# Graph layer kernel: half of a unit of sums is computed earlier, its results are laid out over two blocks, and residual loads go ahead of stores

### What does this kernel compute?

```python
def reference(x, adj, sf, weight, wgt_alpha, act_alpha, act_alpha2):    # x (2048, 512), adj (2048, 2048), float32
    # layer 0: quantized weights and activations
    support = relu(matmul(x_int, w_int) * scale)
    q = round(min(support / act_alpha2, 1) * 15)
    x = layernorm(x + matmul(adj, q) * scale)
    # layer 1
    a = (adj + adj.T) * 0.5 + eye
    dinv = sum(a, axis=1) ** -0.5
    y = adj @ (dinv[:, None] * a * dinv[None, :])
    return layernorm(x + matmul(y, x))
```

### Which lines change?

Unit 1's first half (`mix(1, 0)`) stands ahead of the statistics of block 0, its second half (`mix(1, 1)`) behind them; `mix(2)` now stands ahead of the statistics of the third plain block. ScalarE's order follows. Unit 1's results go to eight contracted blocks of 128 columns each, over the columns of block 0 and block 1, instead of four blocks of 256 columns; the matmuls of the products read and write their 256 columns as two pieces of 128. The places of unit 2's and unit 3's results are exchanged accordingly, and so are the waits that protect them. SyncE issues both residual loads of a pair of blocks, then both stores.

```diff
-    FORMS = (((14, 0), (15, 0), (14, 1), (15, 1)), ((2, 0), (3, 0), (3, 1), (5, 0))) * 3
+    FORMS = (((14, 0), (3, 0), (14, 1), (15, 0)), ((2, 0), (15, 1), (3, 1), (5, 0))) * 3
...
         def t_cell(h, f, t):
             if h == 1:
-                v = (at_hi, at_lo)[t][:, J * f:J * f + J, 0:FH]
+                g, c = f // 2 * H, f % 2 * P
+                return (at_hi, at_lo)[t][:, g:g + H, c:c + P].rearrange("p (k b) c -> p k b c", b=2)
...
-            for m in range(NB - 1):
-                i = m % 2
-                if m + 2 < NB:
-                    sp.wait_ge(x5_free, m + 1)
-                    sp.dma_start(xe[:, i, :], x1_d[ROWS[m + 2]]).then_inc(ld_xe[i], 16)
-                sp.wait_ge(ln_out, NB + m + 1)
-                sp.dma_start(out_blk[ROWS[m]], x1t[:, i, :]).then_inc(st_o[i], 16)
+            for m in range(0, NB, 2):
+                for i in range(2):
+                    if m + 2 < NB:
+                        sp.wait_ge(x5_free, m + i + 1)
+                        sp.dma_start(xe[:, i, :], x1_d[ROWS[m + i + 2]]).then_inc(ld_xe[i], 16)
+                for i in range(2):
+                    if m + i < NB - 1:
+                        sp.wait_ge(ln_out, NB + m + i + 1)
+                        sp.dma_start(out_blk[ROWS[m + i]], x1t[:, i, :]).then_inc(st_o[i], 16)
...
                     if w == 1:
-                        act.wait_ge(x5_ready, 2)
+                        act.wait_ge(x5_ready, 1 if s < 2 else 2)
                     if w == 2:
-                        act.wait_ge(x5_ready, 3 if s < 2 else PLAIN)
+                        act.wait_ge(x5_ready, 3 if s < 3 else PLAIN)
...
             mix_high(0)
+            mix_high(1)
             normalise(NB)
-            mix_high(1)
             normalise(NB + 1)
+            mix_high(2)
             normalise(NB + 2)
-            mix_high(2)
             normalise(NB + 3)
...
             mix(0, 1)
+            mix(1, 0)
             moments(NB)
-            mix(1)
+            mix(1, 1)
             moments(NB + 1)
+            mix(2)
             moments(NB + 2)
-            mix(2)
             moments(NB + 3)
             mix(3)
...
+            def halves(v):
+                return v.rearrange("p (b c) -> p b c", c=P)
...
                     u = q_u if k < H else z
-                    return u[:, k, t, n * FH:(n + 1) * FH]
+                    return halves(u[:, k, t, n * FH:(n + 1) * FH])
...
                     if kp >= J:
-                        return (at_hi, at_lo)[t][:, J * f + kp - J, 0:FH]
+                        g, c = f // 2 * H + 2 * (kp - J), f % 2 * P
+                        return (at_hi, at_lo)[t][:, g:g + 2, c:c + P]
                     v = z[:, kp, t, :] if f < 2 else t_outer[:, kp, t, :]
-                    return v[:, f % 2 * FH:(f % 2 + 1) * FH]
+                    return halves(v[:, f % 2 * FH:(f % 2 + 1) * FH])
...
-                        mm = nc.tensor.matmul(ps[:, bank, n * FH:(n + 1) * FH], a[:, 2 * kp + q, m * P:(m + 1) * P],
+                        mm = nc.tensor.matmul(halves(ps[:, bank, n * FH:(n + 1) * FH]), a[:, 2 * kp + q, m * P:(m + 1) * P],
```

### What does the profiler show before the change?

One profiled execution on the slowest core, in us unless ns is written; L12 is line 12 of the kernel. 1 busy time (PEld: TensorE's weight loads), 2 busy tenths in 40 slices (PEclk: granted clock), 3 DMA queues, 4 the chain that ended last, 5 costly groups with the idle time before them and its releaser, 6 DMA issues. The chain is left out here.

```text
span 513.6 us, 7702 instructions
## 1 busy us (share of the span) xinstructions
PE 499.6 (97%) x2955; PEld 307.5 (60%) x2955; DVE 443.7 (86%) x631; ACT 223.8 (44%) x383; POOL 139.4 (27%) x187
## 2 busy tenths in 40 slices
PE   8999999999999999999999999999999999999991
PEld 7788656465554444444444444444446888888880
DVE  5898778987797889889979888989499999999975
ACT  3688767888482144334233324225044304224221
POOL 2654000545235716300000000000313333624601
PEclk9999999999999999999999999999999999999996
DMA  8910645839589843423333233303011101021023
GB/s 295 398 44 1 216 153 161 311 113 297 206 173 266 320 163 126 159 92 116 106 100 112 94 108 98 102 22 123 22 41 63 43 22 63 22 82 63 22 83 103
DMA packets 36221, 65.51 MB, mean 128 GB/s; under 512 B 11096, under 2 KB 11864, under 8 KB 36056
## 3 DMA queue, kind: packets, MB, share of 16 engines
q1 hardware_dynamic: 33792, 57.55, 35.3%
q0 software_dynamic: 2240, 7.34, 3.8%
q10 hardware_dynamic: 152, 0.13, 0.1%
HBM read 50.33 MB, written 11.53 MB: 120 GB/s over the span
## 5 line engine op out<-in xcount | busy, mean ns | idle before, releaser
L1393 PE MATMUL ps<-nat,bb 128*128 128x512 f16 x768 | 165.9, 379 | 0.0
L1393 PEld LDWEIGHTS ps<-nat,bb 128*128 128x128 f16 x768 | 75.1, 98 | 90.6
L1322 PE MATMUL ps<-q_u,at_hi 128*128 128x512 f16 x256 | 97.0, 379 | 0.0
L1322 PE MATMUL ps<-q_u,at_lo 128*128 128x512 f16 x256 | 97.0, 379 | 0.0
L609 ACT ACTIVATE bb<-sa,dk 128x512 f16<-128x512 f32 x64 | 44.0, 717 | 112.8 <-DVE sa L914 69.2
L476 POOL TENSOR_TENSOR rv<-mv,cst 128x1 f32<-128x1 f32 x15 | 13.5, 902 | 242.3 <-DVE mv L903 177.7
L930 DVE SCALAR_TENSOR_TENSOR bb<-sa,dk,bb 128x512 f16<-128x512 f32 x64 | 46.2, 748 | 19.5 <-ACT bb L609 19.2
L576 ACT ACTIVATE x1t<-lnb,rv 128x512 f32<-128x512 f32 x31 | 24.7, 808 | 62.3 <-POOL rv L483 62.3
L858 DVE SCALAR_TENSOR_TENSOR at_lo<-ps,s_a,at_hi 128x512 f16<-128x512 f32 x56 | 39.4, 745 | 9.7 <-ACT at_hi L553 9.6
L553 ACT ACTIVATE at_hi<-ps,s_a 128x512 f16<-128x512 f32 x56 | 37.9, 685 | 19.0 <-PE ps L1291 9.8
L914 DVE SCALAR_TENSOR_TENSOR sa<-at_lo,inv_a,sa 128x1024 f32<-128x1024 f16 x32 | 44.2, 1382 | 1.1
(11 more groups left out here) (172 smaller groups left out, 875.8 us busy)
## 6 DMA issues: line engine op xcount, KB each, us to landing
sa<-in_adj_dram SPq DMA_DIRECT2D x32, 512.0 KB, 3.8
nat<-in_adj_dram SPq DMA_DIRECT2D x28, 512.0 KB, 7.5
lnb<-in_x_dram SPq DMA_DIRECT2D x16, 256.0 KB, 3.8
x_scratch<-x1t POOLq DMA_DIRECT2D x16, 256.0 KB, 3.5
lnb<-x_scratch SPq DMA_DIRECT2D x16, 256.0 KB, 2.7
out_dram<-x1t SPq DMA_DIRECT2D x15, 256.0 KB, 2.1
at_hi<-in_x_dram SPq DMA_DIRECT2D x3, 1024.0 KB, 13.3
z_scratch<-bb POOLq DMA_DIRECT2D x12, 256.0 KB, 5.3
```

Of the source, the lines that this page charges most:

```text
L1322: mm = nc.tensor.matmul(ps[:, m % J, :], a[:, k, m * P:(m + 1) * P], q_sb[:, k, :], start=(k == 0 and a is at_hi), stop=(k == NB - 1 and a ...
L1393: mm = nc.tensor.matmul(ps[:, u_bank(i), :], bb[:, n % 2, a, kk, j * P:(j + 1) * P], z[:, k, t, :], start=(k == 0 and a + t == 0), stop=(k ...
```

### How long did it take before?

| what | value |
|---|---|
| time, median of 3 | 515.56 us (514.9 to 515.62) |
| profiled execution, time | 515.46 us |
| profiled execution, span | 513.6 us |
| PE busy | 499.6 us (97%) |
| DVE busy | 443.7 us (86%) |
| ACT busy | 223.8 us (44%) |
| POOL busy | 139.4 us (27%) |

### What did the forecast say?

TensorE was taken to bound the stretch, with VectorE's lateness costing only at the end, at most 5.9 us. Gains 2.4 + 1.3 + 1.5 = 5.2 us, taken from 515.56, gave 510.4 us, range 509.6 to 512.6.

### Did it help?

New time over old: 0.9891, so faster.

| | before | after |
|---|---|---|
| time, median | 514.9 us (5 runs, 514.43 to 515.62) | 509.39 us (5 runs, 509.0 to 509.86) |
| profiled span | 513.6 us | 507.4 us |
| PE busy | 499.6 us | 499.0 us |
| DVE busy | 443.7 us | 443.8 us |
| VectorE's wait ahead of block 0's statistics | 7.19 us | 0.16 us |

The kernel is faster: the ratio of the times is 0.9891, 95% interval 0.9876 to 0.9905, and the medians differ by 514.9 - 509.39 = 5.51 us. No engine does less work; VectorE arrives earlier at the end.

What follows compares the result with a forecast made beforehand.

Steps and rivals of the forecast that it cites:

- TensorE bounds the stretch, and VectorE's lateness costs only at the end.: 440 to 480 us: TensorE busy all 40.00 us, VectorE 39.58; VectorE runs behind without holding TensorE up.
- The moved half, 6.8 us, fits into the 7.19 us of idle time, but a wait for the fourth plain block takes most of it; 2.4 us are kept.: Before block 0's statistics: six operations of unit 1 fill VectorE's idle time; unit 3 starts about 397.6 instead of 400.07 us.
- The 2.4 us travel to the last pairs.: From unit 3's start VectorE is saturated, so its 2.4 us head start reaches the last pairs of blocks.
- With the loads first both waits go, 2.7 us.: Last two pairs: VectorE's waits of 1.26 and 1.46 us for the second residual load, queued behind a store, vanish.
- 5.9 us are the most that the change can win.: Kernel's end: cap from the last matmul (starts 501.9, lasts 0.27 us) to its product's addition at 508.13 us.
- the prediction's own sum: Gains on the chain ending the kernel: 2.4 + 1.3 + 1.5 = 5.2 us, under the 5.9 us cap.
- Matmuls that read two distant pieces of 128 columns may take 10 ns longer, 10 us over 1,008 of them.: Products' matmuls: strongest way to the other side, kernel about 520 us; chance of slower 0.05.

### Why was the prediction right in its mechanism and its range missed?

The prediction was 510.4 us with a range of 509.6 to 512.6; measured were 509.39 us, 0.21 us under the range.

The main cause of the gain: VectorE, which merges the products, trails TensorE at the end. I call "lateness" the time from the last matmul's start to the start of the addition of its product; it fell from 6.24 to 0.70 us. Two separate things took that time away. With only the residual loads put ahead of the stores in the kernel before, it took 512.16 us, with a lateness of 3.10 us; seven runs of the kernel before beside it took 515.3 us. With everything changed except the early half of the sums it took 512.44 us, lateness 3.12 us. With everything changed except the order of loads and stores it took 512.43 us, lateness 2.81 us. With both it takes 509.39 us.

- *TensorE bounds the stretch, and VectorE's lateness costs only at the end.* Right. In 440 to 480 us TensorE was busy 40.00 us before and after, and from the start of block 0's statistics to the last matmul's start it took 135.52 us in both. Behind the last addition the two profiled executions took 7.33 and 7.32 us to their end, so that the lateness goes into the time one to one.
- *The moved half, 6.8 us, fits into the 7.19 us of idle time, but a wait for the fourth plain block takes most of it; 2.4 us are kept.* Right: the wait is 4.29 us, and 2.38 us are kept. With the early half put back, unit 3 started 33.71 us after block 0's statistics; before the change it was 33.70 us, after it 31.32 us.
- *The 2.4 us travel to the last pairs.* Right: 3.10 - 0.70 = 2.40 us of lateness between the kernel with the loads alone and the full change.
- *With the loads first both waits go, 2.7 us.* The direction was right, the size is not one number. In the profiles of before and after, 3.16 us go from unit 3's first sum to the last addition. The list's idle figures (1.26 and 1.46 us) leave out waits that the list does not mark: from the start of the operation ahead to the start of the waiting one took 1.67 and 1.87 us, and 0.33 us without a wait, so the two cost 1.34 and 1.54 us, and a third, unmarked one in an earlier pair another 0.22 us. But a second profile of the unchanged kernel has a lateness of 5.33 us instead of 6.24, so that the loads' order is worth 2.2 us there; with the early sums it is worth 2.1 and 1.9 us (lateness 2.81 and 2.58 us against 0.70). The prediction put both waits down to the queue's order alone. That held for the last pair: 1.46, 1.35, 1.29 and 1.03 us in four profiles with the old order. The wait in the pair ahead was 1.26 us in one profile of the unchanged kernel, 0.50 us in the other, and about 0.2 us, unmarked, with the old order and early sums; its length went with the issue of the load on SyncE's queue, which took 1.65, 1.11 and 0.42 us. The Trainium skill, page "DMA: Bandwidth & Descriptors", section "Anatomy of one DMA — SWDGE (gpsimd) path", says that any semaphore wait is served on the issuing sequencer before dispatch, not by the DMA engines. The traces agree: with the old order the load was issued at 490.91 us, 0.39 us after the store at 490.52 us that had waited for its row. With the loads first the same load goes out in the 0.80 us from 475.99 us on, over ten microseconds earlier.
- *5.9 us are the most that the change can win.* This is the step that failed. As a bound on the lateness it held: with the idle time filled as well, the lateness fell to 0.31 us, that is by 6.24 - 0.31 = 5.93 us, and VectorE then waited for products. But the prediction used it as the lower end of the range of the time: 515.56 - 5.9 = 509.66, rounded to 509.6. That took one median of three runs as the level before, and put a shift of TensorE's own end at nothing. Over five runs the median was 514.9 us, 0.66 us lower. And in the profile after, TensorE's last matmul started 0.72 us earlier than in the one before, so the two profiled executions differ by 6.27 us, more than the 5.9 us. From the level of 514.9 us the prediction's own sum gives 514.9 - 5.2 = 509.7 us, 0.3 us above the measured time. The drop in lateness, 5.54 us, and the drop of the medians, 5.51 us, agree more closely than they can be known: with the second profile of the unchanged kernel the drop in lateness is 5.33 - 0.70 = 4.63 us, and how much of the medians' difference is TensorE's own end is open.
- *Matmuls that read two distant pieces of 128 columns may take 10 ns longer, 10 us over 1,008 of them.* They do not: 273 ns each as before, 110.0 us from first to last start of the products against 109.9 us. The count was wrong too: 288 of the 1,008 read from distant rows. No row stood behind the 10 ns.

### What carries over to other kernels?

When one engine is full and another trails it, measure the lag at the end: the time from the last operation of the full engine to the one that consumes its result. All speed-ups of the trailing engine can win no more than that together; with 0.70 us of lag left, a further 1.6 us brought at most 0.4 us here. The bound holds for the lag, not for the difference of two measured times, which also contains what the full engine's own end does. In a queue with program order, issue what the next step needs before what must wait for the last step's result. And a bound worked out to a tenth of a microsecond must be set against a level known as well: runs of the kernel before spread over 1.4 us, from 514.26 to 515.68 us.

### What did the runs show of the hardware that was not expected?

- The opening differs between profiles. Over the eight of them the last matmul started between 501.17 and 502.43 us, though the code up to the changed stretch is the same. The difference is there after 30 us. These are the same eight matmuls in the kernel after, the earliest, and with the old order of loads and stores put back in it, the latest:

```profile
29.14 2.11 PE L1274 MATMUL ps<-wi,xit 128*128 128x512 f32 x8
```

```profile
30.40 2.09 PE L1272 MATMUL ps<-wi,xit 128*128 128x512 f32 x8
```

  They start 1.26 us apart, and so do the last matmuls. From these eight to the last matmul it is 472.0 us in seven profiles and 472.2 us in the eighth. Two profiles of one kernel differed by 0.30 and 0.24 us in their last matmul's start, different kernels by up to 1.26 us. An estimate from the timed runs, less the lateness and the time behind it in each kernel's profile: the last matmul started at 501.0 to 501.8 us in the five runs of the kernel after, and at 501.9 to 502.2 us in the four runs without the early half. So part of it may belong to the build and not to the run. The cause is open.
- The issue of one load or store on SyncE's queue took 0.32 to 0.47 us as a rule. Of the 200 issues after 395 us in the eight profiles eight took longer, 0.88 to 1.65 us, and all eight overlap a packet of 16 KB on the DMA queue of kind "instruction"; of the 192 others 13 do. The two profiles of the kernel before have the long issue on one and the same load, and so do, on another load, the two with the old order and early sums. That the packet delays the issue is not shown, since some issues beside one took their usual time.
- GpSimd's three operations on 128x1 that turn a variance into a scale take very different times, and the long ones stand beside VectorE's sums. These are GpSimd's rows after the change, first beside statistics that read PSUM or one tile, then beside VectorE's sums of unit 3:

```profile
395.50 0.19 POOL L479 TENSOR_TENSOR rv<-mv,cst 128x1 f32<-128x1 f32 x1 [15.11 <-DVE mv L906]
395.77 0.55 POOL L484 TENSOR_TENSOR rv<-rv,nhalf 128x1 f32<-128x1 f32 x1
396.42 0.27 POOL L486 TENSOR_SCALAR rv<-mv,rv 128x1 f32<-128x1 f32 x1
397.13 1.07 POOL L479 TENSOR_TENSOR rv<-mv,cst 128x1 f32<-128x1 f32 x1 [0.45 <-DVE mv L906]
398.28 1.42 POOL L484 TENSOR_TENSOR rv<-rv,nhalf 128x1 f32<-128x1 f32 x1
399.80 1.81 POOL L486 TENSOR_SCALAR rv<-mv,rv 128x1 f32<-128x1 f32 x1
```

Beside sums whose two inputs lie in SBUF the three took 4.5 us from start to end, beside the statistics 1.2 us. The Trainium skill, page "SBUF — State Buffer", section "Who interferes with whom", says that a VectorE instruction with two SBUF inputs contends with a GpSimd instruction that reads SBUF. This trace agrees. It cost nothing here, since ScalarE's first piece of unit 3 (402.37 us) was in time for VectorE (404.89 us).
